# A recurrence layer on eight cores: two products and a subtraction move from VectorE and TensorE to GpSimd, coefficients move to PSUM, and four engines get new orders of work

## The edit

- The combination of `n1` and `n2` leaves TensorE (`a_sum`) for two GpSimd operations, S0 and S1, in place in `n1`. The signs of the A tables are turned in the table stage to suit.
- The product `fm` with the forget gate, and `c1M` (split in `t1` on ScalarE and a product) and `c2M` (a subtraction), leave VectorE for GpSimd. VectorE's double product `pM` becomes two products of half its size, `pM1` and `pM2`; `pM2` takes in the constant of `c2M`.
- The coefficients D, E, b4, e4, b and a lie in the two PSUM banks of `pD`, in turn with the step size, in place of SBUF.
- VectorE's operations with both inputs in SBUF (`w`, `nT`, `n1`, `n2`, `av`) stand together, and GpSimd starts its work of a turn with a wait on the last of them.
- Each engine works in turns that take parts of units up to three apart; `xnT` and `fi` have three buffers, `nt`, `d` and `c1M` two. x is loaded unit by unit in six buffers. ScalarE writes `ot` in another order of its axes (8 contiguous elements innermost), and the store of `ot` follows `ot_done` alone.
- In VectorE's code `settled(k)` waits until all but the last k of its own operations have ended.

```diff
-def staged_x(s, i):
-    return s["stage"][:, i * B * FULL:(i + 1) * B * FULL].rearrange("p (b n) -> p b n", b=B)
-
-
...
+def staged_x(s, u):
+    return s["stage"][:, u % NXT * FULL:(u % NXT + 1) * FULL]
+
+
+def unit_of_x(x, u):
+
+    return x[u % B, u // B]
...
+V_ORDER = (("c1N", 0), ("c2N", 0), ("b4", 0), ("pN", 0), ("e4", 0), ("b", 0), ("v", 0), ("pM2", 0), ("a", 0), ("pM1", 0), ("beta", 0), ("alpha", 0),
+           ("w", 0), ("nT", 1), ("n1", 0), ("n2", 0), ("av", 0), ("g", 1), ("m2", 1), ("m1", 1), ("T2", 1))
+A_ORDER = (("TT", 0), ("D", 0), ("E", 0), ("st", 0), ("sq", 0), ("xn", 3), ("fi0", 2), ("t1", 1), ("tt", 1), ("fi1", 2), ("sp", 1), ("sT", 1))
+P_ORDER = (("fs", 2), ("S0", 0), ("S1", 0), ("c2M", 1), ("fm", 0), ("nt", 2), ("p", 2), ("d", 2), ("c1M", 2))
+FIRST_TURN, LAST_TURN = -3, UNITS + 2
+
+
...
+        pG = ctx.enter_context(nc.psum_tensor("pG", [P, 2, 512], F32))
+        pO = ctx.enter_context(nc.psum_tensor("pO", [P, 2, 512], F32))
         pD = ctx.enter_context(nc.psum_tensor("pD", [P, 2, 512], F32))
+        bank0, bank1 = pD[:, 0, :], pD[:, 1, :]
...
+            for i in range(FIRST_TURN, LAST_TURN):
+                u = i + 3
+                if 0 <= u < UNITS:
+                    pe.wait_ge(a_done, an("xn", u))
+                    after(pe, a_done, an("fi1", u - 1))
+                    half(u, 0)
+                u = i
+                if 0 <= u < UNITS:
+                    after(pe, ot_done, u)
+                    pe.wait_ge(v_done, vn("av", u))
+                    for j in range(2):
+                        pe.matmul(pO[:, j, :], s["ident"][:, :], av[:, j * 512:(j + 1) * 512], start=True, stop=False)
+                        for w in range(4):
+                            pe.matmul(pO[:, j, w * P:(w + 1) * P], staged_x(s, u)[:, (4 * j + w) * P:(4 * j + w + 1) * P], s["ident"][:, :],
+                                      start=False, stop=False, is_transpose=True)
+                u = i + 1
+                if 0 <= u < UNITS:
+                    pe.wait_ge(v_done, vn("m1", u))
+                    component(0, "ident", m1, 0, True)
+                    component(1, "ident", m1, 1, True)
+                    component(0, "nident", m2, 1, False)
+                    component(1, "ident", m2, 0, False).then_inc(pe_bx, 1)
+                u = i
+                if 0 <= u < UNITS:
+                    pe.wait_ge(p_done, pn("fm", u))
+                    for j in range(2):
+                        last = pe.matmul(pO[:, j, :], s["ident"][:, :], fm[:, j * 512:(j + 1) * 512], start=False, stop=True)
+                    last.then_inc(pe_fin, 1)
+                u = i + 3
+                if 0 <= u < UNITS:
+                    pe.wait_ge(a_done, an("fi0", u))
+                    half(u, 1)
+                u = i + 2
+                if 0 <= u < UNITS:
+                    after(pe, v_done, vn("alpha", u - 1))
+                    for bank in range(2):
+                        pe.matmul(pD[:, bank, :], s["ones"][:, :], view(s["b_parts"][:, 2 * C:2 * C + 1], [0, 4], [1, C]), start=True, stop=False)
+                        for w in range(4):
+                            last = pe.matmul(pD[:, bank, w * C:(w + 1) * C], xnT[u % NG][:, 4 * bank + w, :],
+                                             s["wd"][:, :], start=False, stop=w == 3)
+                    last.then_inc(pe_d, 1)
+                    after(pe, v_done, vn("v", u - 1))
+                    for w in range(SW):
+                        last = pe.transpose(pT[:, w // 4, w % 4 * P:(w % 4 + 1) * P], xnT[u % NG][:, w, :], s["ident"][:, :])
+                    last.then_inc(pe_xn, 1)
...
+            for i in range(FIRST_TURN, LAST_TURN):
+                u = i
+                if 0 <= u < UNITS:
+                    act.wait_ge(v_done, vn("nT", u))
+                    step("TT", u, TT, nT, ACT.Square)
+                    act.wait_ge(v_done, vn("g", u))
+                    act.wait_ge(p_done, pn("d", u))
+                    step("D", u, bank0, d[u % 2], ACT.Square)
+                    act.wait_ge(a_done, an("D", u))
+                    step("E", u, bank1, bank0, ACT.Square)
+                    after(act, p_done, pn("c2M", u - 1))
+                    step("st", u, st, nt[u % 2], ACT.Square, bias=s["half"][:, :])
+                    act.wait_ge(v_done, vn("T2", u))
+                    step("sq", u, sq, T2, ACT.Square, bias=s["half"][:, :])
+                u = i + 3
+                if 0 <= u < UNITS:
+                    b = u % B
+                    act.wait_ge(x_in[u % NXT], (u // NXT + 1) * 16)
+                    after(act, pe_f, 2 * (u - NG + 1))
+                    after(act, pe_xn, u - NG + 1)
+                    step("xn", u, flat(xnT[u % NG][:, :, :]), staged_x(s, u), ACT.Identity,
+                         bias=s["nmr_c"][:, b:b + 1], scale=s["rstd_c"][:, b:b + 1])
+                u = i + 2
+                if 0 <= u < UNITS:
+                    act.wait_ge(pe_f, 2 * u + 1)
+                    after(act, p_done, pn("fm", u - NG))
+                    step("fi0", u, flat(fi[u % NG][:, 0:4, :]), flat(pG[:, :, :]), ACT.Sigmoid)
+                u = i + 1
+                if 0 <= u < UNITS:
+                    act.wait_ge(p_done, pn("nt", u))
+                    after(act, p_done, pn("c1M", u - 1))
+                    step("t1", u, t1, nt[u % 2], ACT.Identity, scale=-1.0, bias=s["minus"][:, :])
+                u = i - 1
+                if 0 <= u < UNITS:
+                    b = u % B
+                    act.wait_ge(pe_fin, u + 1)
+                    after(act, n_out[b], n_stores(u))
+                    if u == 0:
+                        wait_tables(act, tab_out)
+                    act.activation(flat(on[:, b, :, :]), flat(pO[:, :, :]), ACT.Copy).then_inc(on_done, 1)
+                u = i + 1
+                if 0 <= u < UNITS:
+                    after(act, v_done, vn("nT", u - 1))
+                    step("tt", u, tt, nt[u % 2], ACT.Square)
+                u = i + 2
+                if 0 <= u < UNITS:
+                    act.wait_ge(pe_f, 2 * u + 2)
+                    step("fi1", u, flat(fi[u % NG][:, 4:8, :]), flat(pG[:, :, :]), ACT.Sigmoid)
+                u = i - 1
+                if 0 <= u < UNITS:
+                    j, b = divmod(u, B)
+                    r, kt = divmod(j, 2)
+                    if u % PH < B:
+                        after(act, x1_out, 48 * r)
+                    act.activation(view(ot[:, 0, b, 0, kt * SW:kt * SW + 1], [B * CG * K, G], [K, CG], [1, SW]),
+                                   view(pO[:, 0, 0:1], [CG, G], [1, CG], [C, SW]), ACT.Copy).then_inc(ot_done, 1)
+                u = i + 1
+                if 0 <= u < UNITS:
+                    act.wait_ge(pe_d, u + 1)
+                    step("sp", u, flat(pD[:, :, :]), flat(pD[:, :, :]), ACT.Softplus)
+                    act.wait_ge(v_done, vn("nT", u))
+                    step("sT", u, sT, nT, ACT.Square, scale=-1.0, bias=s["half"][:, :])
...
+            for i in range(FIRST_TURN, LAST_TURN):
+                u = i
+                if 0 <= u < UNITS:
+                    Ar, Ai = (tab[u // B % 2][:, k, :] for k in range(2))
+                    settled()
+                    step("c1N", u, tsc(c1N, nT, -1.0, bank0, ALU.add, ALU.mult))
+                    v.wait_ge(a_done, an("sT", u))
+                    settled()
+                    step("c2N", u, tsc(c2N, sT, -0.25, bank0, ALU.add, ALU.subtract))
+                    v.wait_ge(a_done, an("sq", u))
+                    settled(0)
+                    step("b4", u, tsc(bank0, sq, 0.75, bank1, ALU.add, ALU.subtract))
+                    settled(0)
+                    step("pN", u, tts(two("pN1"), view(bank0, [0, 2], [1, HALF]), two("c1N"), ALU.mult))
+                    settled()
+                    step("e4", u, tsc(bank1, T2, 1.0, bank1, ALU.add, ALU.mult))
+                    settled(0)
+                    step("b", u, tsc(bank0, pN2, 1.0, bank1, ALU.add, ALU.subtract))
+                    v.wait_ge(pe_bx, u + 1)
+                    settled()
+                    step("v", u, tts(w2c(VV), w2c(SP), banks(pT), ALU.mult))
+                    v.wait_ge(p_done, pn("c2M", u))
+                    settled()
+                    step("pM2", u, tsc(pM2, c2M, -0.25, bank0, ALU.add, ALU.mult))
+                    settled()
+                    step("a", u, tsc(bank1, pN1, 1.0, bank1, ALU.add, ALU.subtract))
+                    v.wait_ge(p_done, pn("c1M", u))
+                    settled()
+                    step("pM1", u, tts(pM1, bank0, c1M[u % 2], ALU.mult))
+                    settled()
+                    step("beta", u, tts(beta, bank1, pM2, ALU.add))
+                    settled()
+                    step("alpha", u, tts(alpha, bank1, pM1, ALU.add))
+                    settled()
+                    step("w", u, tts(w2c(SP), pair(beta), w2c(VV), ALU.mult))
+                if 0 <= i + 1 < UNITS:
```

(223 more changed lines are left out.)

132 lines of the change are left out of this document (9 added, 123 removed).

## The program it belongs to

```python
forget_gate = sigmoid(xn @ Wf + bf + 2.0)
input_gate = sigmoid(xn @ Wi + bi)
delta = softplus(xn @ Wd + bd) * 0.1
# Ar, Ai, Br, Bi: tables over height, width and 64 channels, the same for all images
inp_r = delta_r * input_r * (Br * xn_r - Bi * xn_i)
inp_i = delta_i * input_i * (Br * xn_i + Bi * xn_r)
for _ in range(16):                       # from h = 0
    Ah_r, Ah_i = Ar * h_r - Ai * h_i, Ar * h_i + Ai * h_r
    h_r, h_i = forget_r * Ah_r + inp_r, forget_i * Ah_i + inp_i
x = x + concatenate([h_r, h_i])           # then layer 2 and the output product
```

## Baseline

| what | value |
|---|---|
| median of 3 runs | 1259.49 us (1259.41 to 1259.60) |
| the profiled execution | 1265.12 us, span of its slowest core 1263.2 us |
| spans of the 8 cores in it | 1250.6 to 1263.2 us, mean granted TensorE clock 0.921 to 0.941 |
| busy share: PE, DVE, ACT, POOL | 84%, 79%, 61%, 33% |
| first layer on the slowest core | first VectorE operation at 170.19 us, second layer's first at 864.54 us |

### Its profile

One profiled execution on the slowest core, in us unless ns is written; L12 is line 12 of the kernel. 1 busy time (PEld: TensorE's weight loads), 2 busy tenths in 40 slices (PEclk: granted clock), 3 DMA queues, 4 the chain that ended last, 5 costly groups with the idle time before them and its releaser, 6 DMA issues. The chain is left out here.

```text
span 1263.2 us, 12219 instructions; the slowest of 8 cores (1250.6 to 1263.2 us)
## 1 busy us (share of the span) xinstructions
PE 1061.8 (84%) x4146; PEld 642.5 (51%) x4146; DVE 997.4 (79%) x1416; ACT 771.0 (61%) x868; POOL 419.2 (33%) x355
## 2 busy tenths in 40 slices
PE   6777069989989898989898998933999999987986
PEld 3322045656555555556565655512454444437886
DVE  2777749999999999999999999933778888753433
ACT  2777646766676766667676667610566666774442
POOL 0455623131313122221313131302344444425775
PEclk9666569999999999999999999975899999997998
DMA  7689650342152233530534214029677777618998
GB/s 218 232 305 316 212 159 17 109 144 81 62 179 92 91 105 108 162 108 32 164 108 139 87 62 145 17 92 201 151 175 175 175 175 176 148 42 207 322 301 236
DMA packets 123612, 190.36 MB, mean 151 GB/s; under 512 B 3890, under 2 KB 96972, under 8 KB 117406
## 3 DMA queue, kind: packets, MB, share of 16 engines
q1 hardware_dynamic: 123550, 189.58, 51.2%
HBM read 117.47 MB, written 72.09 MB: 150 GB/s over the span
## 5 line engine op out<-in xcount | busy, mean ns | idle before, releaser
L1010 PE MATMUL pC<-xn,tp 112*128 112x512 f32 x512 | 235.1, 613 | 0.0
L845 POOL TENSOR_TENSOR tmp<-fi 128x512 f32<-128x512 f32 x32 | 40.7, 1271 | 497.6 <-DVE n L824 482.9
L1195 POOL TENSOR_SCALAR xn<-xg,rstd_x,nmr_x 112x1024 f32<-112x1024 f32 (+1 forms) x128 | 105.8, 846 | 200.4 <-PE pC L1010 115.8
L1010 PEld LDWEIGHTS pC<-xn,tp 112*128 112x128 f32 x512 | 96.9, 195 | 109.9 <-issue 107.6
L632 PE MATMUL pZ<-n,nident 128*128 128x512 f32 x192 | 97.3, 616 | 60.4 <-DVE n L823 60.3
L721 ACT ACTIVATE tmp<-tmp 128x512 f32<-128x512 f32 x128 | 77.1, 626 | 99.8 <-POOL tmp L848 98.8
L603 PE MATMUL pZ<-first,xnT 128*128 128x256 f32 x512 | 134.9, 387 | 0.0
L1164 DVE TENSOR_TENSOR hs<-zt,pC 64x512 f32<-64x512 f32 x128 | 86.8, 679 | 30.3 <-ACT zt L1055 27.7
L701 ACT ACTIVATE fi<-pZ 128x1024 f32<-128x1024 f32 x64 | 65.5, 1024 | 73.4 <-PE pZ L603 72.9
L603 PEld LDWEIGHTS pZ<-first,xnT 128*128 128x128 f32 x512 | 99.7, 195 | 20.1 <-issue 0.7
L1055 ACT ACTIVATE zt<-pC 64x512 f32<-64x512 f32 x128 | 75.8, 593 | 55.8 <-PE pC L1010 44.7
(11 more groups left out here) (147 smaller groups left out, 2292.4 us busy)
## 6 DMA issues: line engine op xcount, KB each, us to landing
xg<-x SPq DMA_DIRECT2D x32, 896.0 KB, 7.1
stage<-tabs SPq DMA_DIRECT2D x16, 1280.0 KB, 7.7
stage<-in_x SPq DMA_DIRECT2D x8, 2048.0 KB, 11.4
stage<-in_x SPq DMA_DIRECT2D x16, 1024.0 KB, 10.4
x<-ot SPq DMA_DIRECT2D x8, 2048.0 KB
x1t<-x1n SPq DMA_DIRECT2D x32, 512.0 KB, 10.1
out_y<-x1t SPq DMA_DIRECT2D x32, 512.0 KB, 7.6
tp<-in_taps SPq DMA_DIRECT2D x32, 448.0 KB, 4.0
```

The costliest lines, as they stand in the source:

```text
L1010: last = pe.matmul(pC[c // 2 % NPS][:, c % 2, :, :], tp[g % NTP][:, cc, dist, :], xn[g % 2][:, cc, :, :, dist:dist + K], start=dist == 0, ...
L1195: p.tensor_scalar(view(dst[:, 0, b, 0, to:to + 1], [K + 1, BLK], [BLK * B * (K + 1), CG], [1, k1 - k0]), src[:, :, b, :, k0:k1], rstd[0:KI ...
```

## Measured

New time over old: 0.9354, so faster.

The kernel took 1178.14 us (median of 4 runs, 1176.64 to 1181.97) against 1259.45 us before: a ratio of 0.9354, 95% interval 0.9332 to 0.9377, or 81.3 us less. In the profiled execution the slowest core's span was 1176.7 us.

The account below looks back on a forecast made before the run. VectorE was taken to bound the first layer: 2.5 us less a unit, 80 us over 32 units, less 5 us for the `ot` store and 4 us for the fill, 71 us gained: 1188 us, range 1172 to 1218 us.

Parts of the forecast that it names:

- VectorE as the bound, before and after: First layer: VectorE bounds it; 19.7 us of operations in a 20.56 us turn before, about 18.0 us a turn after.
- The count of operations: VectorE per unit: 11 full and 12 half become 9 and 12, 17.5 us; with waits 18.0, so 2.5 us less.
- GpSimd just fits: First layer: GpSimd's ten half-size portions, 12.7 us, plus VectorE's 5.1 us stretch that it waits out, add to 17.8 us.
- overlap of the two engines: GpSimd's and VectorE's operations delay each other wherever they overlap; part of the strongest way to a slower time.
- The prediction's slower case: Engines delay each other and the shared-bank chain opens: 3 us more on each of 32 units, about 1284 us; slower 0.07.
- The chain through the shared banks: Step size shares banks with coefficients: `alpha`, matmuls, softplus and `g` form a chain, covered by 5.1 us of VectorE work.
- longer waits for the store of `ot` ahead of softplus: ScalarE, held up 11.2 us in 24 units before, waits longer with shorter turns, now ahead of softplus; 5 us taken off.
- The step that failed: The `ot` store's hold-up of ScalarE, 11.2 us in 24 units, gets longer as turns get shorter; 5 us taken off.
- the longer fill: First layer: deeper turns take longer to fill; 4 us taken off the gain.

## Looking back

### Why the prediction was right, and which terms of its sum were off

The main cause: VectorE's queue sets the length of each of the first layer's turns, and it became 2.73 us shorter, from 20.56 to 17.83 us, 31 times over: 84.7 us of the 85.8 us between the two profiled executions, both as means of the 8 cores.

**VectorE as the bound, before and after: right.** It was read from the queue of before, where 19.7 of 20.56 us were operations; no run tests it for that kernel. For the kernel after a run does: with one more full operation of 1.13 us for VectorE in each unit the turn grew by 1.13 us and the kernel by 35.1 us, while GpSimd only waited longer. So 1 us of VectorE's work in a unit costs the kernel after 31 us.

**The count of operations: right, a little low.** The prediction had 9 full and 12 half operations left, 17.5 us, and 18.0 us with waits; it took 17.83 us, so the gain per turn was 2.73 us where 2.5 us was forecast. Two full operations less are 2.27 us. The rest is waiting: before, 20.56 us held 19.7 us of operations and about 0.9 us of waits, 0.46 us of it for TensorE's sum; after, 17.83 us holds 17.4 us of operations and 0.44 us, which are three waits of VectorE for its own last result. `b4`, `pN` and `b` start 0.79, 0.73 and 0.72 us after the half ahead of them, where 0.60 us is the rule.

**GpSimd just fits: right.** 12.7 us of work and a stretch of 5.1 us were forecast; they were 12.5 and 5.3 us. `c1M` ends 0.02 us before VectorE's stretch begins.

**That overlap of the two engines was the danger: right, and larger than said.** The prediction's slower case, in which the two delay each other wherever they overlap, had 3 us more a unit and 1284 us. With the coefficients put in SBUF, everything else the same, the turn was 7.5 us longer and the kernel took 1414.9 us, 12% more than before the change. So the coefficients in PSUM are what keeps the gain: without them the change would have lost 155 us. That the gain itself comes from the work moved to GpSimd is read from the count, two full operations or 2.27 us less of the 2.73 us; no run puts a moved operation back. With GpSimd's wait for `av` left out, `fs` and the stretch met, and the kernel took 1207.4 us: that wait is worth 29 us, more than a third of the gain. The page "SBUF — State Buffer" of the Trainium skill, in "Who interferes with whom", says that VectorE with two SBUF inputs contends with GpSimd where that reads SBUF, and with at most one input in SBUF, outside its two-port modes, doesn't; by that rule the three kernels come out as they did, and the traces agree: `fs` 2.34 us beside `w` and 1.27 us alone, `m1` 1.22 us beside GpSimd.

**The chain through the shared banks is covered: right.** Softplus ended 1.31 us before `g` could start. With ScalarE's write of `ot` put back in its old axis order, 0.97 us longer, the kernel took the same 1177.0 us, so most of that slack was really free.

**The terms that were off are small ones, nearly all on the same side.** 5 us were taken off for longer waits for the store of `ot` ahead of softplus. There were none at all, where before ScalarE had waited 12.7 us for it, in six of the 32 units. The step that failed took the store's time of before as given and only made the turn shorter. The time itself changed. Below are DMA issues (SPq) in the kernel before, where `ot` was ready to be stored at 515.05 us, and the ScalarE operation that waited for the store:

```profile
516.29 0.43 SPq L556 DMA_DIRECT2D stage<-tabs  x1
516.76 0.79 SPq L551 DMA_DIRECT2D stage<-in_x  x1
517.60 12.96 SPq L582 DMA_DIRECT2D x<-ot  x3
```

```profile
535.28 1.98 ACT L715 ACTIVATE ot<-pZ 128x1024 f32<-128x1024 f32 x1 [2.06 <-DMA x<-ot]
```

After, `ot` was ready at 476.95 us:

```profile
476.97 6.71 SPq L571 DMA_DIRECT2D x<-ot  x3
```

```profile
493.76 1.02 ACT L720 ACTIVATE ot<-pO 128x1024 f32<-128x1024 f32 x1
```

So before, the store was issued 2.6 us after `ot` was ready, right behind two loads of 2.3 MB together, and held ScalarE until 17.7 us after its issue. After, it is issued at once; ahead of it lie a load of 0.5 MB, issued 4.7 us before, and the store of `on`, issued 2.8 us before. No DMA data move on this core from 488 to 490 us, so it had landed within 11 us, 5.8 us before `ot` is written again. Putting back the old axis order of `ot` didn't bring the wait back; that the place of the store in its queue is the reason is read from these rows, and no run changed it alone.

4 us were taken off for the longer fill: the first unit was done 3.3 us later, as a mean of the cores, so that term held as far as this can be told, with single cores several us apart.

The end of the layer, which the sum left out, is 5.1 us shorter. On the slowest cores of the two executions it is 4.4 us, in these parts. 2.0 us come from the last unit's sum and `fm`. Before, TensorE did the sum alone after 9.0 us without work, and its mean granted clock from 830.2 to 836.8 us was 0.56, so the lower level of 1.2 GHz for most of it; then came VectorE's `fm`, 7.8 us in all. Below are the rows, and the stretch with the busy time of PE, PEld, DVE, ACT and POOL, the granted clock, DMA share and GB/s:

```profile
830.09 1.22 DVE L824 TENSOR_TENSOR n<-ld,stage 128x1024 f32<-128x1024 f32 x1
830.23 3.78 PE L632 MATMUL pZ<-n,nident 128*128 128x512 f32 x4 [9.01 <-DVE n L823]
836.84 1.22 DVE L768 TENSOR_TENSOR fm<-fi,pZ 128x1024 f32<-128x1024 f32 x1 [5.53 <-PE pZ L632]
```

```profile
830.20:836.80 6.60, 6.57 (x9) 2.87 (x10) 1.11 (x1) 0.00 (x0) 0.00 (x0) 0.56 0.00 0
```

After the change GpSimd does both in 5.8 us:

```profile
746.59 1.22 DVE L806 TENSOR_TENSOR av<-tmp,vv 128x1024 f32<-128x1024 f32 x1
746.75 2.18 POOL L849 TENSOR_TENSOR n<-n 128x512 f32<-128x512 f32 x1 [9.70 <-DVE n L803]
...
750.24 2.35 POOL L863 TENSOR_TENSOR fm<-fi,n 128x1024 f32<-128x1024 f32 x1
```

These rows also show the exclusion in the changed kernel itself: S0 (L849) started under `av` and took 2.18 us in place of 1.27 us, while `av` took its usual 1.22 us. Of the other 2.4 us at the end, 0.8 us are ScalarE's last two copies, 2.73 us before and 1.94 us after with the new order of `ot`, and 1.2 us lie between them and the second layer, whose start waits for the stores.

The sum, put right: 71 us forecast, and 4.7 us more from the turns, 5 us from the store, 0.7 us from the fill and 5.1 us from the end, less 0.7 us in what follows the layer, make the 85.8 us between the profiled executions. The medians lie 81.3 us apart, 10 us more than forecast.

### What to carry to other kernels

Work moved from a full VectorE to an idle GpSimd paid here to the degree that the two didn't meet with both of VectorE's inputs in SBUF: 81 us gained with the two kept apart, 52 us with GpSimd's wait left out, 155 us lost with the coefficients in SBUF. So put one input of VectorE's intermediate values in PSUM, gather the operations that can't have it in one stretch, and let GpSimd wait that stretch out, even though its data are ready. Cost it as a sum: GpSimd's work plus the stretch has to stay within VectorE's turn (12.5 and 5.3 us in 17.83 us here; no run goes beyond it). When a change also moves a DMA in its queue, read its wait anew in place of scaling the old one, and sum the fill and the end of the stage separately from its turns.

### What the runs showed of the hardware that wasn't expected

- The two engines take turns, operation by operation, and either can be the one held. Beside `av`, GpSimd's S0 alone was longer, by 0.9 us. In the kernel without the wait, `w` held `fs` and `fs` then held `nT`, by 1.07 and 1.08 us. With the coefficients in SBUF, `c2N` (L766) took 2.83 us and `fm` on GpSimd 2.79 us in place of 2.37 us.
- A wait of VectorE for its own last result isn't free: 0.72 to 0.79 us from start to start in place of 0.60 us. The page "VectorE: DVE Perf Modes" of the Trainium skill, in "The DRAIN you can't avoid", says of a row of copies that a semaphore after each costs nothing extra. Here a wait for the result before the last is free, and one for the last costs 0.12 to 0.19 us, so for these operations the measurement decides.
- Writing a coefficient to PSUM costs VectorE nothing that the pitch shows: L783, which writes to PSUM, starts 0.60 us after L781 and is followed by the next half after 0.60 us, as halves in SBUF were.
- ScalarE's copy of a full tile from PSUM took 1.98 us with neighbouring elements 64 bytes apart in the output and 1.02 us with 8 contiguous elements innermost. The order in which it reads PSUM changed with it, so the output alone isn't shown to be the reason.
